# A graph attention kernel: the projection group moved behind the context matmuls of each step

## What was changed

In every step from the second stage of the first pair on, TensorE runs the step's projection group behind the context and not ahead of it. In the same stages each group is listed one step earlier, so that the first step of a stage has two z groups and the last step has none. ScalarE and VectorE take their part of a group from the same list, at the place in their own order that they had before. The first stage of the first pair stays as it was. No instruction is added or removed.

```diff
-    SCHEDULE = [[("z", 2, 0)], [("z", 3, 0)], [("q", 1, 0)], [("z", 0, 1)], [("z", 1, 1)], [("q", 0, 1)], [("k", 0, 1)],
-                [("k", 1, 1)]]
+    SCHEDULE = [[("z", 2, 0), ("z", 3, 0)], [("q", 1, 0)], [("z", 0, 1)], [("z", 1, 1)], [("q", 0, 1)], [("k", 0, 1)],
+                [("k", 1, 1)], []]
...
                     for ps, cols in halves:
                         done = nc.tensor.matmul(ps, ql[:, rows], kh[:, cols], start=False, stop=True)
                     done.then_inc(scores_made, 1)
-                for kind, j, of, n in groups_of(last, g):
+                for kind, j, of, n in groups_of(last, g) if p == 0 and g < TILES else []:
                     if kind == "reach":
...
                         nc.tensor.matmul(ps, high, zz[:, i, 1, :], start=False, stop=False)
                         done = nc.tensor.matmul(ps, low, zz[:, i, 0, :], start=False, stop=i == TILES - 1)
                     done.then_inc(ctx_made, 1)
+                for kind, j, of, n in [] if p == 0 and g < TILES else groups_of(last, g):
+                    if kind == "reach":
+                        pe.wait_ge(proj_split, p * PAIR_GROUPS + bank_free(n))
+                        pe.wait_ge(later_sums_made, 2)
+                        spread_reach(bank(n), 0, [sums[:, c:c + 1] for c in range(1, 2 * L, L)], proj_made)
+                    elif kind == "peak":
+                        peak_spread(p, j, of, n)
+                    else:
+                        projection(p, last, kind, j, of, n)
```

## The program it belongs to

```python
for k in range(2):
    q = einsum('bnd,fd->bnf', x, Wq[k]) + bq[k]          # F = 128
    kk = einsum('bnd,fd->bnf', x, Wk[k]) + bk[k]
    scores = where(mask, -1e10, einsum('bof,bif->boi', q, kk) / sqrt(128))
    attn = where(mask, 0, softmax(scores, axis=2))
    ctx = einsum('bnd,ed->bne', einsum('boi,bid->bod', attn, x), Wc[k])
    x = layer_norm(x + ctx, ln_g[k], ln_b[k])            # mask = (adj == 0)
```

## The kernel as it stood

| what | before |
| --- | --- |
| median of three executions | 697.3 us |
| profiled execution | 697.29 us, span 695.3 us |
| TensorE matmul busy | 684.4 us (98%), granted clock 0.998 |
| VectorE busy | 626.6 us (90%) |
| ScalarE busy | 512.9 us (74%) |
| chain that ended last | TensorE 95%, VectorE 2% |
| one mask (128x1024) on VectorE | 1218 ns, 128 of them |
| one low half of the probabilities on VectorE | 1219 ns |
| one penalty on VectorE | 0.68 us |
| one transpose of the probabilities (DMA) | 3.8 us from issue to landing |

### Profiler output for the unedited kernel

The page is one execution under the profiler, slowest core; times in us unless marked ns, Lnnn a source line. Parts: engine busy times, 40 slices in busy tenths (PEclk is TensorE's granted clock), DMA queues, the critical chain, the costliest instruction groups (busy, mean ns, idle before and its releaser), DMA issues.

```text
span 695.3 us, 14755 instructions
## 1 busy us (share of the span) xinstructions
PE 684.4 (98%) x5101; PEld 502.3 (72%) x5101; DVE 626.6 (90%) x1295; ACT 512.9 (74%) x840; POOL 489.8 (70%) x809
## 2 busy tenths in 40 slices
PE   8899999999999999999999999999999999999996
PEld 6577767777776777767777776777767777776765
DVE  6899989999998998999999998899989989888897
ACT  6877897767777788776777778877686777777661
POOL 4997766677667676677667667667767667667686
PEclk9999999999999999999999999999999999999999
DMA  9886899899999999789999798898999985586474
GB/s 334 293 190 157 180 238 193 183 181 208 220 200 216 194 189 241 159 198 214 209 219 215 185 196 211 190 208 182 210 213 177 249 176 121 116 147 127 108 151 122
DMA packets 351298, 134.15 MB, mean 193 GB/s; under 512 B 325492, under 2 KB 342904, under 8 KB 351224
## 3 DMA queue, kind: packets, MB, share of 16 engines
q1 hardware_dynamic: 350768, 132.41, 86.5%
q0 software_dynamic: 160, 0.52, 0.2%
q10 hardware_dynamic: 296, 0.26, 0.1%
HBM read 43.52 MB, written 8.39 MB: 75 GB/s over the span
## 4 chain that ended last, share of the span: by engine, by line
PE 95%; DVE 2%; issue 1%; DMA 1%; ACT 1%; POOL 0%; POOLq 0%; DVEq 0%; ACTq 0%
PE proj_ps L1121 23%; PE ctx_ps L1256 16%; PE ctx_ps L1257 16%; PE ctx_ps L1258 16%; PE scores_ps L1227 8%; PE scores_ps L1221 8%; PE scores_ps L1222 8%; PE ctx_ps L1121 1%; DMA landing<-halves 1%; DVE halves L1003 1%; PE scores_ps L1273 0%; PE proj_ps L1162 0%; DVE masked_scores L994 0%; ACT probs_ps L767 0%; DVE y L1030 0%
## 5 line engine op out<-in xcount | busy, mean ns | idle before, releaser
L1256 PE MATMUL ctx_ps<-z,landing 128*128 128x256 f16 x1024 | 279.1, 273 | 1.0 <-DVE y L1030 0.6
L1257 PE MATMUL ctx_ps<-z,landing 128*128 128x256 f16 x1024 | 279.1, 273 | 0.0
L1258 PE MATMUL ctx_ps<-z,landing 128*128 128x256 f16 x1024 | 279.1, 273 | 0.0
L994 DVE CUSTOM_DVE_ANT_0 masked_scores<-scores_ps,penalty 128x1024 f32<-128x1024 f32 x128 | 156.0, 1218 | 30.3 <-PE scores_ps L1227 28.8
L767 ACT ACTIVATE probs_ps<-masked_scores,exp_bias,minus_scale 128x1024 f32<-128x1024 f32 x124 | 149.8, 1208 | 4.2
L1003 DVE SCALAR_TENSOR_TENSOR halves<-probs_ps,halves 128x1024 f16<-128x1024 f32 x124 | 151.1, 1219 | 0.0
L646 POOL TENSOR_TENSOR var_eps<-moments,eps 128x1 f32<-128x1 f32 x124 | 28.1, 227 | 150.1 <-DVE moments L1052 150.1
L787 ACT ACTIVATE halves<-probs_ps 128x1024 f16<-128x1024 f32 x124 | 125.7, 1014 | 2.2
L1256 PEld LDWEIGHTS ctx_ps<-z,landing 128*128 128x128 f16 x1024 | 100.2, 98 | 19.7 <-DVE y L1030 0.9
L1257 PEld LDWEIGHTS ctx_ps<-z,landing 128*128 128x128 f16 x1024 | 100.2, 98 | 18.0
L1258 PEld LDWEIGHTS ctx_ps<-z,landing 128*128 128x128 f16 x1024 | 100.2, 98 | 11.6
(11 more groups left out here) (150 smaller groups left out, 1047.8 us busy)
## 6 DMA issues: line engine op xcount, KB each, us to landing
adj_in<-in_adj SPq DMA_DIRECT2D x56, 512.0 KB, 4.7
nodes<-in_x SPq DMA_DIRECT2D x32, 256.0 KB, 3.5
out<-nodes SPq DMA_DIRECT2D x31, 256.0 KB, 2.9
nodes<-in_adj SPq DMA_DIRECT2D x8, 512.0 KB, 6.8
landing<-halves SPq DMA_TRANSPOSE x127, 3.8
xT<-x_halves SPq DMA_TRANSPOSE x56, 3.9
landing<-in_L_gnn_Wc SPq DMA_DIRECT2D x2, 256.0 KB, 5.0
gain<-in_L_gnn_ln_g POOLq DMA_DIRECT2D x1, 256.0 KB, 6.4
```

The lines of the kernel that those rows point to most:

```text
L994: nc.vector.tensor_tensor_reduce(out=masked_scores[:, :], in0=scores_ps[:, :], in1=penalty[s % 2][:, t, :], scale=-1.0 / SCALE, scalar=3e3 ...
L1256: nc.tensor.matmul(ps, high, zz[:, i, 0, :], start=i == 0, stop=False)
L1257: nc.tensor.matmul(ps, high, zz[:, i, 1, :], start=False, stop=False)
L1258: done = nc.tensor.matmul(ps, low, zz[:, i, 0, :], start=False, stop=i == TILES - 1)
```

## Timing with the edit

The edit cost 17.9% of the run time.

The changed kernel takes 822.0 us (820.61 to 822.67) against 697.3 us: 1.1785 times as long, with a 95% interval of 1.1769 to 1.1801. One of the three executions of the kernel before took 1469.97 us; it is in the median and not in the ratio. The profiled execution has a span of 818.5 us, 123.2 us more than before, at a granted clock of 0.999.

What follows compares the result with a forecast made beforehand. The prediction took TensorE to bound the kernel. From 698 us, some 15 us of stalls in the last steps of about 14 stages and about 7 us in other steps led to 718 us, with 8 chances in 10 between 703 and 730.

Steps and rivals of the forecast that it cites:

- nothing is gained: TensorE, busy for 684.4 of 695.3 us, bounds the kernel and its matmuls stay as they are: at best no gain.
- When the group is ready: The group now ends with its step; for q and k VectorE's low half comes 1.5 us into the next step.
- What waits for it: TensorE's following scores wait for VectorE's mask; a 5.2 us step stalls only in worst cases, 0.2 to 0.7 us.
- The late mask itself: TensorE's stall for the next mask: 0.7 to 1.5 us in each stage's last step, some 15 us; other steps about 7.
- Its sums: Following scores can start 4.6 to 5.4 us into the step; some 15 us and about 7 us lead to 718 us.
- VectorE's idle time might take up the waits: VectorE's idle 69 us absorbs the waits, its mask is in time even in the short step; time stays 698 us.
- the probabilities' transposes come late: Transposes could be late for TensorE's context, which starts 1.3 us earlier in its step; would add to the sum, no size.

## Looking back

### Why the prediction was wrong

The prediction said 718 us, with 703 to 730 as its range; the kernel takes 822.0. The direction was right, the size was about 100 us short. The step that failed is what waits for the late group: the forecast had the scores wait for the mask, and the context's wait for y was not in its sum.

The main cause of the slowdown is a wait of TensorE's context for VectorE's y. The context of tile g-3 takes the bank of tile g-5, so it waits for the y of tile g-5. VectorE takes that y behind the low half of the projection group of step g-1, and that group now ends only when step g begins. The profile puts 96.7 us down to this wait, and 0.6 us before. Read from the starts of blocks, contexts that start right behind a late y are 120.0 of the 120.7 us that the fourteen stages between the first and the last lose. With y alone put ahead of the low half the kernel took 722.09 us, and the recorded wait was 0.3 us.

- **That nothing is gained** held: TensorE was busy for 98% of the span with work that the change leaves as it is, and it ended slower.
- **When the group is ready** held: the low half of q starts 1.5 us into the next step, by forecast and in the trace.
- **What waits for it** is the step that failed. The prediction followed VectorE's order from the low half through the moments to the next mask and its release, and took the following scores as the first of TensorE's work to be held. In that same order y stands between, and it releases a context due 1.3 us into the step, while those scores are due 5.2 us into it. After a q or k group y ends about 2.8 us into the step, after a z group about 1.9. That makes a step last 6.8 and 5.9 us in place of 5.2, some 1.6 and 0.7 us of stall in nearly every step, where the prediction let a step stall "only in its worst cases". Over eight steps it came to 50.1 us a stage in place of 41.7.
- **The late mask itself** isn't what the change costs: in the profile after, the scores wait for it for 0.5 us, as before. With y moved ahead of the low half it shows. Of the 22.4 us that these fourteen stages then lose, late scores are 15.5 and contexts still behind a y 7.0. The forecast had some 22 us for the mask alone, so it is partly luck that this run, at 722.09 - 697.34 = 24.8 us of loss, comes so near to it; y is also off the path to the mask there. Its last steps of a stage last 4.5 to 4.9 us in place of 3.9, a stall of 0.6 to 1.0 us where the forecast had 0.7 to 1.5. One part was not foreseen: the mask also waits for ScalarE's exponential, which stands behind the late high half, 4.6 us in all in that run.
- **Its sums** have a slip that isn't what failed: 1.5, 2.4, 1.2 and 0.1 are 5.2 us, where it put 5.4 as the upper end, and 697.3 with 15 and 7 us is 719, where it said 718.
- **That VectorE's idle time might take up the waits** was the way named to no slowdown. It failed: VectorE's share fell from 90% to 77%, so it idled more, because it stood before the low half in program order and could not take y. The y at 276.41 belongs to a context whose last matmul started at 265.46. The Trainium skill, "PSUM — Partial Sum Buffer", section "Engine vs sequencer instructions", says that VectorE's queue is strictly first in, first out. The trace agrees: y starts 0.79 us after the low half starts, at 276.41, though VectorE had just idled 1.40 us.
- **That the probabilities' transposes come late** did not happen: 0.3 us.
- **The dealing to the step ahead** is not the cause: with the group moved behind the context but kept in its old step the kernel took 836.2 us, 14 us more than with both. With the group between the halves of the context, so that it ends 1.3 us before the step does, and VectorE's order unchanged, it took 729.65 us.

### What to carry to other kernels

Before work is moved within a step, list every wait of the bottleneck engine in that step and the time at which each is due, and then walk the other engine's program order from the delayed instruction on: everything behind it is late too, and what counts is the release that is due first, not the last one of the chain. With two buffers, a release that stands behind a foreign instruction on an in-order engine inherits that instruction's lateness. Putting the release ahead of it gave back 100 of 125 us here.

### What the runs showed that was not expected

TensorE's busy time rose from 684.4 to 704.1 us with the same 5101 matmuls, although they were not slower. Matmuls overlap in the records: those of the scores start 0.22 us apart while one is recorded as 0.38 us, and ahead of each stall of the context the last of them counts in full, 0.16 us more. At 111 such places that is an estimated 18 us. So 19.7 us of the loss hide in the busy time, and the idle time alone (818.5 - 704.1 = 114.4 us, against 10.9 before) understates it. The Trainium skill, "Perfetto Trace Analysis", in its opening note, calls matmul busy time a bad metric because matmuls are pipelined; this trace agrees, with a busy time that grew while no work did.

VectorE's has_edge, a small instruction on 128x2 elements that marks rows with an edge, took 0.21 us in most steps and 0.4 to 0.8 in others: in 29 of 64 executions before the change and in 15 after it. Each of these 44 ended within 0.04 us behind the end of a GpSimd instruction. It stands ahead of y, so its length can reach TensorE: with the group between the halves of the context, 16 of the 19 waits that the profile puts down to y in the fourteen stages between the first and the last followed such a long one. No run here moved the GpSimd work, so the tie is seen and not tested.
